# A knowledge-tracing transformer with a cross-attention layer on 8 cores: first transfers reordered, distances in one VectorE step per head part, key blocks and divisions all on GpSimd

## The diff under test

Six things. (1) The sync engine's first transfers are reordered: the norms, the padding parts and the next rows are issued ahead of the feed-forward weights, the group loads fall at other places, and the padding parts no longer come after the weights. (2) In `SYNC_PLAN` and `TENSOR_PLAN` the third group's context load and its projection `2.k.0` stand later. (3) `x` is computed by eight VectorE instructions, one for each head and key part, which take `rz1` as a per-partition scalar; the GpSimd step `pf` (position times `rz1`) and its buffer are gone. (4) All `diag` and all `pn` steps are on GpSimd; 13 `diag` and 12 `pn` steps had been on VectorE. (5) `biases` stands earlier in GpSimd's plan. (6) All plans, bank and slot strings are new.

```diff
 TENSOR_PLAN = """
-0.k.0 0.v.0 0.v.1 0.scores.0.0 0.scores.0.1 0.hide.0.0 0.k.1 1.k.0 0.hide.0.1 0.kx 0.vx 0.scores.1.0 0.scores.1.1
-1.k.1 0.fold 1.kx 0.hide.1.1 0.hide.1.0 0.t2.0.0.0 1.scores.0.0 0.t2.0.0.1 0.t2.0.1.0 0.att.0.0 0.t2.0.1.1
-1.scores.0.1 1.hide.0.0 2.k.0 0.t2.1.0.0 0.att.0.1 0.t2.1.0.1 0.t2.1.1.0 0.o.0 1.hide.0.1 0.t2.1.1.1 1.v.0
...
+0.k.0 0.scores.0.0 0.scores.0.1 0.v.0 0.vx 0.k.1 0.v.1 0.hide.0.1 0.hide.0.0 0.kx 0.fold 1.k.0 0.scores.1.0
+0.scores.1.1 0.t2.0.0.0 0.hide.1.0 1.kx 1.k.1 0.t2.0.0.1 0.att.0.0 0.t2.0.1.0 0.t2.0.1.1 0.att.0.1 0.hide.1.1
+1.scores.0.0 0.o.0 1.v.0 0.t2.1.0.0 0.t2.1.0.1 1.scores.0.1 0.turn.0.1 0.att.1.0 1.hide.0.0 0.t2.1.1.0 0.up.0.0
+0.t2.1.1.1 0.up.0.1 0.att.1.1 1.hide.0.1 1.v.1 0.o.1 0.up.0.3 1.scores.1.0 0.up.0.2 1.scores.1.1 2.k.0 2.k.1
...
 POOL_PLAN = """
...
+0.diag.0.0 0.diag.0.1 0.diag.1.0 0.diag.1.1 0.diag.3.0.0 0.pn.0.0 0.biases 0.pn.0.1 1.diag.0.0 0.pn.1.0 1.diag.0.1
...
 SYNC_PLAN = """
-0.load.ctx_f 0.load.x_f 0.load.pad_mask 1.load.ctx_f 0.load.ctx_t 1.load.x_f 0.load.x_t 1.load.pad_mask 1.load.ctx_t
-2.load.ctx_f 2.load.pad_mask 2.load.ctx_t 3.load.pad_mask 2.load.x_f 1.load.x_t 2.load.x_t 3.load.x_f 3.load.ctx_f
...
+0.load.ctx_f 0.load.x_f 1.load.ctx_f 0.load.pad_mask 0.load.ctx_t 1.load.x_f 0.load.x_t 1.load.pad_mask 1.load.ctx_t
+1.load.x_t 2.load.x_f 2.load.pad_mask 2.load.ctx_t 2.load.ctx_f 3.load.x_f 2.load.x_t 3.load.ctx_t 3.load.x_t
...
@@ setup of the sync engine, from the rows on
-                for g, step in early[4:]:
-                    load(g, step[1])
+                load_early(4, 2)
+                sp.dma_start(norms[:, :, :, :].rearrange("p i n d -> p (i n d)"),
+                             bass.AP(t["norms"].tensor, 0, [[0, P], [1, 2 * len(TOKEN_NORMS) * D]])).then_inc(norms_in, 16)
                 sp.wait_ge(zeros_ready, 1)
                 sp.wait_ge(rows_ready, 1)
                 for i in range(3):
                     sp.dma_start(row_bias[i:i + 1, :, :], rows_parts[:, i, :]).then_inc(rows_out, 16)
-                sp.dma_start(norms[:, :, :, :].rearrange("p i n d -> p (i n d)"),
-                             bass.AP(t["norms"].tensor, 0, [[0, P], [1, 2 * len(TOKEN_NORMS) * D]])).then_inc(norms_in, 16)
-                sp.dma_start(next_rows.rearrange("p n d -> p (n d)"),
-                             bass.AP(t["next_rows"].tensor, 0, [[0, P], [1, 4 * D]])).then_inc(next_rows_in, 16)
-                bring_ffn(0)
-                bring_small(sp, LATE_W)
                 sp.wait_ge(pads_ready, 1)
                 for i in range(3):
                     sp.dma_start(pad_parts_dram[i].rearrange("(b s) -> b s", b=B), pads_parts[:, i, :]
                                  ).then_inc(pads_out, 16)
+                sp.dma_start(next_rows.rearrange("p n d -> p (n d)"),
+                             bass.AP(t["next_rows"].tensor, 0, [[0, P], [1, 4 * D]])).then_inc(next_rows_in, 16)
+                bring_ffn(0)
+                load_early(6, 2)
+                bring_small(sp, LATE_W)
                 sp.wait_ge(pads_out, 16 * 3)
@@ distance
-                after(dve, g, "pf", u)
-                x = xd[:, XD_SLOT[g, u], :]
+                after(dve, g, "rz1", u)
+                n, x = UNIT[g, u], xd[:, XD_SLOT[g, u], :]
                 sums = es[:, E_SLOT[g, u], 1:2 * XW + 1].rearrange("p (r h k) -> p r h k", r=2, h=2)
-                far = pf[:, PF_SLOT[g, u], :].rearrange("p (r h k) -> p r h k", r=2, h=2)
-                nc.vector.tensor_tensor(late_of(x), sums[:, :, :, 0:S], far[:, :, :, 0:S], ALU.mult)
-                return nc.vector.tensor_tensor(early_of(x), sums[:, :, :, S:SEEN], far[:, :, :, S:SEEN], ALU.mult)
+                for i in range(UH):
+                    r, h, e = i // 4, (i // 2) % 2, i % 2
+                    part, keys = ((late_of(x), slice(0, S)), (early_of(x), slice(S, SEEN)))[e]
+                    ins = nc.vector.scalar_tensor_tensor(out=part[:, r, h, :], in0=sums[:, r, h, keys], scalar=rz1[:, n, i:i + 1],
+                                                         in1=pos[:, int(STRICT[u[0]]), keys], op0=ALU.mult, op1=ALU.mult)
+                return ins
```

More of the change, by code:

```diff
@@ L86 @@
[L86 to L95, removed]
@@ new lines @@
+1.scores.0.0 0.o.0 1.v.0 0.t2.1.0.0 0.t2.1.0.1 1.scores.0.1 0.turn.0.1 0.att.1.0 1.hide.0.0 0.t2.1.1.0 0.up.0.0
+0.t2.1.1.1 0.up.0.1 0.att.1.1 1.hide.0.1 1.v.1 0.o.1 0.up.0.3 1.scores.1.0 0.up.0.2 1.scores.1.1 2.k.0 2.k.1
+1.t2.0.0.0 0.half.0 1.hide.1.1 1.t2.0.0.1 1.hide.1.0 0.down.0 1.t2.0.1.0 0.turn.1.1 1.att.0.0 1.t2.0.1.1 2.scores.0.0
+1.att.0.1 2.v.0 0.turn.0.2 1.o.0 1.t2.1.0.0 2.scores.0.1 1.t2.1.0.1 0.v.2 1.turn.0.1 2.hide.0.0 1.t2.1.1.0 0.k.2
+1.t2.1.1.1 1.att.1.0 1.up.0.0 2.hide.0.1 1.up.0.3 1.att.1.1 2.scores.1.0 1.o.1 1.up.0.2 1.up.0.1 2.scores.1.1
@@ new lines @@
+2.t2.0.0.0 2.v.1 1.half.0 2.hide.1.0 2.t2.0.0.1 2.t2.0.1.0 1.down.0 2.t2.0.1.1 2.att.0.0 0.scores.2.0 2.att.0.1
+2.hide.1.1 1.turn.1.1 2.o.0 0.scores.2.1 3.k.1 2.t2.1.0.0 1.k.2 2.t2.1.0.1 2.turn.0.1 2.t2.1.1.0 2.att.1.0 2.t2.1.1.1
+0.hide.2.1 2.up.0.0 2.att.1.1 2.up.0.2 2.up.0.1 2.up.0.3 0.hide.2.0 3.v.1 2.half.0 1.turn.0.2 2.down.0 0.t2.2.0.0
+0.t2.2.0.1 0.t2.2.1.0 0.t2.2.1.1 0.att.2.0 0.att.2.1 1.scores.2.0 0.o.2 1.scores.2.1 2.turn.0.2 1.v.2 1.hide.2.0
+0.turn.2.1 2.o.1 0.up.2.0 1.hide.2.1 0.up.2.2 0.up.2.3 0.up.2.1 3.scores.1.0 0.half.2 2.turn.1.1 0.down.2 3.hide.1.0
@@ new lines @@
+3.scores.1.1 1.t2.2.0.0 1.t2.2.0.1 2.k.2 0.turn.2.2 1.t2.2.1.0 1.t2.2.1.1 3.hide.1.1 1.att.2.0 1.att.2.1 0.q 1.o.2
+2.scores.2.0 2.v.2 1.turn.2.1 0.scores.3.0.0 1.up.2.0 3.t2.1.0.0 1.up.2.3 3.t2.1.0.1 1.up.2.2 3.t2.1.1.0 2.hide.2.0
+3.t2.1.1.1 3.att.1.0 2.scores.2.1 3.att.1.1 1.up.2.1 3.o.1 0.scores.3.0.1 1.half.2 1.down.2 0.scores.3.1.0 2.t2.2.0.0
+0.t2.3.0.0.0 2.t2.2.0.1 2.hide.2.1 3.turn.1.1 0.t2.3.0.0.1 0.scores.3.1.1 2.kx 0.att.3.0.0 0.t2.3.0.1.0 0.t2.3.0.1.1
+2.att.2.0 0.t2.3.1.0.0 0.att.3.0.1 2.t2.2.1.0 2.t2.2.1.1 0.t2.3.1.0.1 2.att.2.1 0.t2.3.1.1.0 0.t2.3.1.1.1 0.att.3.1.0
@@ new lines @@
+0.att.3.1.1 1.vx 2.o.2 3.k.0 3.v.0 2.turn.2.1 3.scores.0.0 2.up.2.0 3.scores.0.1 2.up.2.1 3.k.2 3.hide.0.0 1.turn.2.2
+2.up.2.3 1.q 2.up.2.2 0.o.3 1.scores.3.0.0 3.hide.0.1 2.half.2 1.scores.3.0.1 3.t2.0.0.0 2.down.2 3.t2.0.0.1
+1.scores.3.1.0 3.t2.0.1.0 3.att.0.0 3.t2.0.1.1 1.scores.3.1.1 3.att.0.1 1.t2.3.0.0.0 3.kx 1.t2.3.0.0.1 3.o.0
+1.t2.3.0.1.0 3.scores.2.0 1.t2.3.0.1.1 1.att.3.0.0 3.scores.2.1 1.t2.3.1.0.0 3.turn.0.1 1.t2.3.1.0.1 1.att.3.0.1
+3.hide.2.0 3.up.0.0 1.att.3.1.0 3.up.0.3 3.up.0.1 3.up.0.2 1.t2.3.1.1.0 3.hide.2.1 1.t2.3.1.1.1 3.half.0 2.turn.2.2
@@ new lines @@
+3.down.0 1.att.3.1.1 2.q 1.o.3 3.turn.0.2 3.t2.2.0.0 2.scores.3.0.0 3.v.2 3.t2.2.0.1 3.t2.2.1.0 3.t2.2.1.1 3.att.2.0
+3.att.2.1 2.scores.3.0.1 3.o.2 2.vx 2.scores.3.1.0 3.turn.2.1 2.scores.3.1.1 3.up.2.0 3.up.2.2 3.up.2.1 3.up.2.3
+2.t2.3.0.0.0 2.t2.3.0.0.1 3.half.2 3.down.2 2.att.3.0.0 2.t2.3.0.1.0 2.t2.3.0.1.1 2.t2.3.1.0.0 2.att.3.0.1 3.turn.2.2
+2.t2.3.1.0.1 2.t2.3.1.1.0 3.q 2.t2.3.1.1.1 3.scores.3.0.0 2.att.3.1.0 2.att.3.1.1 3.scores.3.0.1 2.o.3 3.scores.3.1.0
+3.scores.3.1.1 3.t2.3.0.0.0 3.t2.3.0.0.1 3.vx 3.t2.3.0.1.0 3.t2.3.0.1.1 3.att.3.0.0 3.t2.3.1.0.0 3.att.3.0.1
@@ L109 @@
+3.t2.3.1.0.1 3.t2.3.1.1.0 3.t2.3.1.1.1 3.att.3.1.0 3.att.3.1.1 3.o.3
 """
 SCALAR_PLAN = """
[L112 to L115, removed]
@@ L131 @@
[L131 to L132 removed]
+0.k.0 0.e1.0.0 0.e1.0.1 0.v.0 0.ln.0.0 0.vx 0.root.0.0 0.effect.0.0 0.k.1 0.ln.0.1 0.root.0.1 0.v.1 0.effect.0.1
+0.e2.0.0 1.k.0 0.e1.1.0 0.e2.0.1 0.e1.1.1 0.t2.0.0.1 0.ln.1.0 0.t2.0.0.0 0.root.1.0 0.effect.1.0 0.att.0.0 0.t2.0.1.0
+0.ln.1.1 0.root.1.1 0.effect.1.1 0.e2.1.0 0.e2.1.1 1.e1.0.0 0.turn.0.1 1.v.0 1.e1.0.1 0.up.0.0 1.ln.0.0 0.att.1.0
@@ new lines @@
+1.root.0.0 0.att.1.1 1.effect.0.0 1.v.1 1.ln.0.1 1.root.0.1 1.effect.0.1 1.e2.0.0 1.e1.1.0 0.up.0.3 1.e1.1.1 1.e2.0.1
+1.ln.1.0 1.root.1.0 1.t2.0.0.1 1.effect.1.0 1.ln.1.1 1.root.1.1 1.t2.0.1.0 1.effect.1.1 1.att.0.0 1.e2.1.0 1.att.0.1
+1.e2.1.1 2.v.0 2.e1.0.0 2.e1.0.1 1.t2.1.1.0 1.turn.0.1 0.k.2 1.t2.1.1.1 2.ln.0.0 2.root.0.0 1.up.0.0 2.effect.0.0
+2.ln.0.1 2.root.0.1 2.effect.0.1 2.e2.0.0 2.e1.1.0 1.up.0.1 2.e2.0.1 2.e1.1.1 2.t2.0.0.0 2.ln.1.0 2.t2.0.0.1
+2.root.1.0 2.t2.0.1.0 2.effect.1.0 2.ln.1.1 2.v.1 2.root.1.1 2.t2.0.1.1 2.effect.1.1 2.e2.1.0 1.turn.1.1 2.e2.1.1
@@ new lines @@
+3.k.1 0.e1.2.1 2.turn.0.1 2.t2.1.1.0 2.t2.1.1.1 0.e1.2.0 0.ln.2.1 0.root.2.1 2.up.0.2 0.effect.2.1 2.up.0.1 0.ln.2.0
+0.root.2.0 0.effect.2.0 0.e2.2.1 0.e2.2.0 1.turn.0.2 0.t2.2.0.1 0.t2.2.1.0 0.t2.2.1.1 0.att.2.0 0.att.2.1 1.e1.2.0
+2.turn.0.2 0.turn.2.1 1.e1.2.1 1.ln.2.0 1.root.2.0 0.up.2.0 1.effect.2.0 0.up.2.2 0.up.2.3 1.ln.2.1 1.e2.2.0 3.e1.1.0
+1.root.2.1 1.effect.2.1 2.turn.1.1 1.e2.2.1 1.t2.2.0.0 3.e1.1.1 1.t2.2.1.0 1.t2.2.1.1 3.ln.1.0 1.att.2.0 3.root.1.0
+1.att.2.1 3.effect.1.0 2.k.2 3.ln.1.1 3.root.1.1 3.effect.1.1 3.e2.1.0 1.turn.2.1 3.e2.1.1 2.e1.2.0 0.e1.3.0.0
@@ new lines @@
```

(61 more changed lines are left out.)

140 lines of the change are left out of this document (35 added, 105 removed).

## What the kernel has to compute

```python
scores = q @ k.T / sqrt(32)                       # q and k by the same weights
sc = softmax(where(dam, scores, NEG)) * src_mask * dam
dist = sqrt(clip((sum(sc) - cumsum(sc)) * abs(i - j), 0))
te = clip(exp(dist * -softplus(gamma)), 1e-5, 1e5)
p = softmax(where(src_mask & dam, scores * te, NEG))
att = p @ v ;  x = layernorm(query + att @ oW.T + ob)
# layers 0 and 2 only
x = layernorm(x + relu(x @ w1.T + b1) @ w2.T + b2)   # 256 -> 1024 -> 256
...
# last: cross-attention of x with the context, wo, residual, layernorm
```

## Baseline

| what | value |
|---|---|
| median of 3 runs (lowest to highest) | 447.65 us (446.61 to 447.9) |
| the profiled execution's own time | 446.81 us |
| its span (slowest core, 5) | 444.9 us |
| PE busy | 376.3 us (85%), 3309 matmuls |
| DVE busy | 359.4 us (81%), 739 instructions |
| ACT busy | 304.3 us (68%) |
| POOL busy | 228.4 us (51%), 275 instructions |
| DMA | 16.33 MB, mean 37 GB/s |

### Its profile

The page is one execution under the profiler, slowest core; times in us unless marked ns, Lnnn a source line. Parts: engine busy times, 40 slices in busy tenths (PEclk is TensorE's granted clock), DMA queues, the critical chain, the costliest instruction groups (busy, mean ns, idle before and its releaser), DMA issues.

```text
span 444.9 us, 9600 instructions; the slowest of 8 cores (437.7 to 444.9 us)
## 1 busy us (share of the span) xinstructions
PE 376.3 (85%) x3309; PEld 275.9 (62%) x3309; DVE 359.4 (81%) x739; ACT 304.3 (68%) x1244; POOL 228.4 (51%) x275
## 2 busy tenths in 40 slices
PE   6588530699999999998999898997879897999993
...
DVE  2997970299999799988898988978997669876994
...
POOL 6274560169396858365183394726670356302570
PEclk9986655588888888899999998999989999999998
DMA  5740495310000000000000000020000000000001
GB/s 151 127 124 1 118 294 200 112 37 24 27 1 1 2 24 25 2 1 2 2 1 1 1 0 2 2 72 1 1 0 28 0 1 1 1 1 3 1 24 49
DMA packets 7323, 16.33 MB, mean 37 GB/s; under 512 B 2594, under 2 KB 3150, under 8 KB 6508
## 3 DMA queue, kind: packets, MB, share of 16 engines
...
## 4 chain that ended last, share of the span: by engine, by line
PE 44%; DVE 25%; DMA 8%; issue 7%; ACT 7%; POOL 5%; SPq 2%; DVEq 0%; POOLq 0%; ACTq 0%
PE gen_ps L827 11%; PE gen_ps L1009 8%; PE gen_ps L913 6%; DMA pad_parts<-xatt_f 4%; PE gen_ps L956 4%; ACT es L1096 3%; POOL pf L687 3%; PE scores_ps L883 3%; PE gen_ps L834 2%; DVE xd L1251 2%; DMA ctx_f<-in_ctx_f 2%; ACT xd L1105 2%; DVE es L1230 2%; PE gen_ps L967 2%; DVE res L1309 2%
## 5 line engine op out<-in xcount | busy, mean ns | idle before, releaser
L1096 ACT ACTIVATE es<-scores_ps,nm 128x128 f32<-128x128 f32 x320 | 112.6, 396 | 16.0 <-DVE nm L1210 10.3
L687 POOL TENSOR_TENSOR pf<-pos,rz 128x512 f32<-128x512 f32 (+1 forms) x48 | 56.7, 1199 | 74.6 <-DVE rz L1222 74.5
L1096 ACT ACTIVATION_READ_ACCUMULATOR es<-scores_ps,nm 128x1 f32 x320 | 75.7, 237 | 0.0
L1105 ACT ACTIVATE xd<-xd,nm 128x128 f32<-128x128 f32 x192 | 69.3, 380 | 2.9 <-DVE nm L1258 2.8
L827 PE MATMUL gen_ps<-f_buf,up_w 128*128 128x256 f32 x256 | 63.0, 399 | 2.9 <-DVE f_buf L616 1.7
L1009 PE MATMUL gen_ps<-down_w,hidden 128*128 128x256 f32 x256 | 62.8, 403 | 1.9 <-DVE hidden L651 1.9
L827 PEld LDWEIGHTS gen_ps<-f_buf,up_w 128*128 128x128 f32 x256 | 49.4, 199 | 13.5 <-DVE f_buf L616 3.8
L1009 PEld LDWEIGHTS gen_ps<-down_w,hidden 128*128 128x128 f32 x256 | 50.6, 202 | 10.8 <-DVE hidden L651 2.3
L1230 DVE TENSOR_TENSOR_SCAN es<-chain,es 128x768 f32<-128x768 bf16 x24 | 47.0, 1957 | 1.5 <-ACT es L1096 1.5
L1376 POOL TENSOR_TENSOR rstd<-moments,eps_col 128x2 f32<-128x2 f32 x24 | 5.6, 233 | 77.3 <-DVE moments L1300 77.2
L1111 ACT ACTIVATE xd<-xd,root_floor 128x768 f32<-128x768 f32 x24 | 22.4, 937 | 33.1 <-DVE xd L1244 33.0
...
## 6 DMA issues: line engine op xcount, KB each, us to landing
...
```

The lines of the kernel that those rows point to most:

```text
L687: ins = ops.tensor_tensor(dst[:, :, :, keys], at, wide(by_query(rz1[:, UNIT[g, u], :], e), n), ALU.mult)
L1096: ins = nc.scalar.activation(out, src, ACT.Exp, bias=nm1[:, n, i:i + 1], accum_out=sums[:, n, i:i + 1])
L1105: ins = nc.scalar.activation(part, part, ACT.Exp, bias=nm2[:, n, i:i + 1], accum_out=z2[:, n, i:i + 1])
```

## Measured

The edit saved 3.0% of the run time.

The changed kernel takes 433.01 us (median of 4 runs, 432.71 to 436.25) against 447.13 us before: a ratio of 0.9704, 95% interval 0.9651 to 0.9757. It is faster by 14.1 us, where 22 us had been forecast; the time lies in the range.

The account below looks back on a forecast made before the run. TensorE and VectorE were taken to bind the kernel together, after a stretch lost near the start. 447.65 - 17 (stall) - 7 (VectorE and new orders) + 1 (GpSimd divisions) = about 425 us, 412 to 437 in 8 of 10 cases.

Parts of the forecast that it names:

- the 21 us stall: TensorE at 2.k.0, 61 to 82 us: lost time on the path, 2 to 6 us returning as transfer waits, 17 us gained.
- VectorE's work stays about equal, its waits shrink: VectorE: 10 to 22 us added, 13.4 and 9.9 us leave, the 12.2 us wait changes; with new orders 7 us gained.
- eight instructions take 1.9 to 2.4 us for a unit: VectorE's distances, 24 units: eight small instructions at 1.9 to 2.4 us against 1,474 ns, adding 10 to 22 us.
- GpSimd's longer divisions cost 1 us, at the tail: GpSimd swaps its position product for blocks and divisions, about even; longer divisions may cost 1 us at the tail.
- The rival: GpSimd stands at earlier biases, weights hold the third context, stall only moved, VectorE up to 22 us more: 451 us; slower 0.03.

## Looking back

### Why the prediction was right in its direction and too low in its time

The main cause of the measured outcome is that TensorE no longer stands at one projection of the third group. In the kernel before it had stood there from 59 to 82 us, as the context for it was issued behind the padding parts and the feed-forward weights. In the changed kernel this wait is 3.6 us in place of 23.2, because the projection stands later in TensorE's order; the load itself is issued later than before, at 83.3 us in place of 72.6. What the stall is worth was measured by another way to remove it: the kernel before with nothing but that load (and one residual) issued ahead of the weights took 423.2 us against 445.7, ratio 0.951, a gain of 22.4 us, where the whole change gained 14.1 us (447.1 to 433.0). All that the changed kernel has beside the end of the stall loses time, taken together.

The ledger, in ratios to the kernel before, with times of 447.1 us for each step:

| kernel | ratio | step |
|---|---|---|
| early loads alone (that context and one residual ahead of the weights) | 0.9511 | -21.9 us |
| and distances in eight instructions | 0.9616 | +4.7 us |
| and all key blocks and divisions on GpSimd | 0.9781 | +7.4 us |
| the change: new orders, and its own transfers in place of the early loads | 0.9704 | -3.4 us |

- That the 21 us stall goes and lies on the path: right. The term was 17 us, as 2 to 6 us of shorter waits for transfers were to come back. In the changed kernel 3.6 us of wait for the third context do come back, inside that span. With the load issued ahead of the weights none comes back, and the stall alone measured 22.4 us. What this term is worth in the changed kernel by itself was not measured.
- That VectorE's work stays about equal, its waits shrink, and this with the new orders gives 7 us: this is the step that failed. VectorE's busy time fell from 359.4 to 345.4 us, more than was forecast, but its idle time stayed at 85.5 us although the stall had left it. Each part, measured on top of the early loads, shows where the 7 us went. The eight instructions gave VectorE 15.9 us more work (357.2 to 373.1) and cost 4.7 us once no stall hides them; in the kernel before, with the stall, they cost 1.2 us (ratio 1.0027). The key blocks and divisions on GpSimd took 24.8 us off VectorE (373.1 to 348.3) and cost 7.4 us all the same, as TensorE's turns then wait 16.7 us in place of 6.5 us for divisions. The new orders with the other reordered transfers, in place of the early loads, gave 3.4 us back, the difference of two ratios whose intervals (0.9753 to 0.981 and 0.9651 to 0.9757) overlap by 0.0004. Together that is +8.7 us in place of -7 + 1 = -6 us (the 7 us gained, and 1 us for longer divisions). That the sum is off by only 8 us is in part luck: against this error of 14.7 us stands the stall, worth 21.9 us in the ledger where 17 were put.
- That eight instructions take 1.9 to 2.4 us for a unit: right, 1.91 us where nothing comes between them and 2.38 us in the mean. Their durations add up to 2.94 us, since neighbours overlap in the record; who prices by that sum expects 35 us more for the distances and finds 20.3. The Trainium skill, "VectorE: DVE Perf Modes", section on the TRN2 errata, says that a VectorE or ScalarE instruction which reads SBUF pays a fixed cost of its own, so that many small tiles pay it many times. The trace agrees: 768 elements take a median of 694 and 419 ns in two instructions, which overlap too, and 1.91 us in eight.
- That GpSimd's longer divisions cost 1 us, at the tail: too small and in the wrong place. A 128x1024 division takes 1.90 us on GpSimd and 1.22 us on VectorE (medians of one run), and in the kernel with the early loads, the eight instructions and all divisions on GpSimd TensorE waited for a division at eight places from 55 to 419 us, not at the tail alone.
- The rival, that GpSimd stands at the earlier biases while the third context is still held by the weights, so that the stall is only moved: the first half came true, GpSimd waited 8.2 us for the next rows. The second did not: the weights had landed at 66.05 us, the context was issued at 83.3 us behind a load that waited for its buffer, and TensorE waited 3.6 us for it. The kernel is far from the 451 us named.
- The padding mask, 11.9 us of the chain of waits in the changed kernel, is no part of it: issued ahead of the weights it left the ratio at 0.970.
- With the two-instruction distances and the GpSimd product put back, the changed kernel took 450.4 to 452.6 us, 4.5% more, with 38.6 us of VectorE's waits for the product. The same swap in the old orders moved 1.2 us. The value of the eight instructions depends on the order around them: in an order that starts 13 of 24 distances 0.10 to 0.14 us behind their factor, a product on another engine is waited for in 19 of them.

What stays open: how the 3.4 us of the last row divide between the orders and the transfers; what the changed kernel would take with its third context issued ahead of the weights, which was not run; and whether the divisions could be placed on GpSimd without their cost.
